# Two attention units per visit in a four-layer transformer stage, with shared PSUM banks

**Profile.** The page is one execution under the profiler, slowest core; times in us unless marked ns, Lnnn a source line. Parts: engine busy times, 40 slices in busy tenths (PEclk is TensorE's granted clock), DMA queues, the critical chain, the costliest instruction groups (busy, mean ns, idle before and its releaser), DMA issues. The chain is left out here.

```text
span 3414.9 us, 72217 instructions
## 1 busy us (share of the span) xinstructions
PE 3197.0 (94%) x19816; PEld 2266.9 (66%) x19816; DVE 2284.2 (67%) x7573; ACT 2030.8 (59%) x6319; POOL 1488.6 (44%) x2586
## 2 busy tenths in 40 slices
PE   6999999999999999999999999999998577799999
PEld 4666666666666666666666666666664322499998
DVE  4777777777777777777777777777775655533333
ACT  4666666666666666666666666666664443344443
POOL 5666666555555555455455554545553232000000
PEclk9999999999999999999999999999999799899999
DMA  2000000000000000000000000000000000000000
GB/s 52 8 7 7 7 7 7 1 20 1 0 1 0 0 0 1 21 1 0 0 1 0 1 2 1 0 0 0 1 0 4 0 0 25 1 10 9 9 9 12
DMA packets 23055, 19.54 MB, mean 6 GB/s; under 512 B 3768, under 2 KB 19760, under 8 KB 22832
## 3 DMA queue, kind: packets, MB, share of 16 engines
q1 hardware_dynamic: 20784, 13.10, 1.3%
q0 software_dynamic: 2048, 4.20, 0.8%
HBM read 13.09 MB, written 4.19 MB: 5 GB/s over the span
## 5 line engine op out<-in xcount | busy, mean ns | idle before, releaser
L449 POOL TENSOR_SCALAR lay_probs<-lay_probs,lay_inverse 128x256 f32<-128x256 f32 (+1 forms) x2048 | 939.6, 476 | 947.9 <-DVE lay_inverse L717 947.1
L898 ACT ACTIVATE lay_probs<-lay_probs,lay_least 128x256 f32<-128x256 f32 (+1 forms) x2048 | 905.2, 443 | 251.0 <-DVE lay_least L708 248.4
L708 DVE CUSTOM_DVE_ANT_0 lay_probs<-lay_ps_score,lay_mask 128x256 f32<-128x256 f32 (+1 forms) x2048 | 606.6, 351 | 399.8 <-PE lay_ps_score L507 335.1
L507 PEld LDWEIGHTS lay_ps_score<-lay_K,lay_Q 64*128 64x128 f32 x4096 | 352.5, 186 | 212.8 <-issue 174.9
L507 PE MATMUL lay_ps_score<-lay_K,lay_Q 64*128 64x256 f32 (+1 forms) x4096 | 472.9, 349 | 4.9 <-DVE lay_least L708 2.4
L421 POOL TENSOR_TENSOR lay_O_lo<-lay_O,lay_O_hi 128x512 fp32r<-128x512 f32 x256 | 348.1, 1360 | 192.3 <-ACT lay_O_hi L920 191.3
L722 DVE COPY lay_probsT<-lay_ps_turn 128x512 f32<-128x512 f32 x512 | 349.0, 682 | 65.5 <-PE lay_ps_turn L534 65.3
L898 ACT ACTIVATION_READ_ACCUMULATOR lay_probs<-lay_probs,lay_least 128x1 f32 x2048 | 383.1, 187 | 0.0
L884 ACT ACTIVATE lay_Q<-lay_ps_piece,lay_bias_qkv 128x512 f32<-128x512 f32 x256 | 174.4, 681 | 278.3 <-PE lay_ps_piece L474 278.3
L553 PE MATMUL lay_ps_head<-lay_probsT,lay_V 128*64 128x256 f32 x2048 | 335.4, 406 | 0.1
L1899 DVE SCALAR_TENSOR_TENSOR exp_total<-exp_ps_y,exp_route_now,exp_total 128x128 f32<-128x128 f32 x512 | 144.2, 344 | 272.0 <-PE exp_ps_y L1815 272.0
(11 more groups left out here) (289 smaller groups left out, 6390.1 us busy)
## 6 DMA issues: line engine op xcount, KB each, us to landing
out<-exp_total SPq DMA_DIRECT2D x16, 256.0 KB, 2.3
first_raw<-in_L_tok_W SPq DMA_DIRECT2D x8, 256.0 KB, 4.8
first_raw_q<-in_L_tok_Wq SPq DMA_DIRECT2D x4, 256.0 KB, 2.7
first_raw_k<-in_L_tok_Wk SPq DMA_DIRECT2D x4, 256.0 KB, 2.9
first_raw_v<-in_L_tok_Wv SPq DMA_DIRECT2D x4, 256.0 KB, 3.7
first_raw_o<-in_L_tok_Wo SPq DMA_DIRECT2D x4, 256.0 KB, 4.6
all_expert_w<-in_L_ffn_w SPq DMA_DIRECT2D x1, 1024.0 KB, 5.4
all_expert_w<-in_L_ffn_w SPq DMA_DIRECT2D x8, 128.0 KB, 4.7
```

Of the source, the lines that this page charges most:

```text
L449: gp.tensor_scalar(probs[k % 2][:, a:b], probs[k % 2][:, a:b], inverse[k % 2][:, q:q + 1], 1.0, ALU.mult, ALU.mult)\
L507: last = pe.matmul(score_ps[h][:, at:at + width], Q[rows, j, first:first + P], K[rows, j, s:s + width], start=True, stop=True)
L708: dve.tensor_tensor_reduce(out=probs[k % 2][:, a:b], in0=score_ps[h][:, own:own + width], in1=mask[:, 2 * P - width:2 * P], scale=SCALE, s ...
L898: act.activation(own, own, ACT.Exp, bias=least[k % 2][:, q:q + 1], scale=-1.0, accum_out=sums[k % 2][:, q:q + 1]).then_inc(exped, 1)
```

**Starting point.**

| what | us |
|---|---|
| median of 3 runs | 3417.2 (3410.84 to 3422.74) |
| profiled execution, its own time | 3416.69 |
| profiled execution, span of the trace | 3414.9 |
| TensorE busy | 3197.0 |
| VectorE busy | 2284.2 |
| ScalarE busy | 2030.8 |
| GpSimd busy | 1488.6 |

**Computes.**

```python
def layer(h, p):
    q = (h @ wq + bq_).reshape(b, s, H, K).transpose(0, 2, 1, 3)
    k = (h @ wk + bk_).reshape(b, s, H, K).transpose(0, 2, 1, 3)
    v = (h @ wv + bv_).reshape(b, s, H, K).transpose(0, 2, 1, 3)
    scores = jnp.einsum('bhqk,bhsk->bhqs', q, k) * scale
    scores = jnp.where(causal, -jnp.inf, scores)
    attn = jax.nn.softmax(scores, axis=-1)
    o = jnp.einsum('bhqs,bhsk->bhqk', attn, v)
    o = o.transpose(0, 2, 1, 3).reshape(b, s, H * K)
    h = h + (o @ wo + bo_)
    ff = jax.nn.relu(h @ w1 + b1_) @ w2 + b2_
    return (h + ff, None)
```

**Patch.** A visit is now to the two units of one head group. TensorE begins it with the values of the last group (both sequences), then takes the scores of both units, then a half of the output projection of the pair before or of the feed-forward sum of the pair two before, then piece, turn, piece, piece, turn, piece. Each unit of a visit has two PSUM banks of its own, in which its turned probabilities overwrite its scores. VectorE copies the heads out ahead of the masks, and masks both units before it inverts either. The low parts of the hidden layer move from VectorE to GpSimd, one V piece of four from ScalarE to VectorE, and the feed-forward sum comes one pair later.

```diff
-    SLOTS = {0: OWN, 1: [("v", 0), ("v", 1)], 2: [("k", 0), ("q", 0)], 3: [("v", 2), ("v", 3)],
-             4: [("k", 1), ("q", 1)], 5: [("f", 0), ("f", 1)], 6: [("f", 2), ("f", 3)], 7: [("k", 2), ("q", 2)]}
+    GROUPS = {0: OWN + [("v", 0), ("v", 1)], 1: [("k", 0), ("q", 0), ("v", 2), ("v", 3)],
+              2: [("f", 0), ("q", 1), ("f", 1), ("k", 1)], 3: [("f", 2), ("q", 2), ("f", 3), ("k", 2)]}
...
-        score_ps = [pool.bank(f"score{h}") for h in range(2)]
-        turn_ps = [pool.bank(f"turn{b}") for b in range(2)]
+        unit_ps = [[pool.bank(f"unit{u}{b}") for b in range(2)] for u in range(2)]
...
@@ GpSimd, pair @@
+                for j in range(JS):
+                    for k in (2 * j, 2 * j + 1):
+                        count = settled(gp, g * UNITS + (k + 1))
...
+                    if j > 0:
+                        O_lo_of(g * JS + (j - 1), j - 1)
+                    elif has_prev:
+                        O_lo_of(g * JS - 1, JS - 1)
+                    if has_prev and j >= 2:
+                        for n in (2 * j - 4, 2 * j - 3):
+                            hidden_lo_of(g - 1, n)
...
@@ TensorE, scores @@
-                if not (known(g, 0) and k == 0):
-                    pe.wait_ge(masked, unit * 4)
+                if not (known(g, 0) and k < 2):
+                    pe.wait_ge(turned_out[0], unit - 1)
+                    pe.wait_ge(turned_out[1], unit - 1)
...
@@ TensorE, values @@
+                pe.wait_ge(turned_out[1], g * UNITS + (2 * j + 2))
+                pe.wait_ge(turned_out[0], g * UNITS + (2 * j + 2))
+                for s in range(2):
...
@@ TensorE, pair @@
-                for k in range(UNITS):
-                    run = pieces_of(k, has_prev, has_next)
-                    scores(g, k, parity)
...
-                        piece(run[0], at, base, of_pair)
-                        at += 1
-                    if k > 0:
-                        turn(g, k - 1, embed and k <= 4)
...
+                for j in range(JS):
+                    if j > 0:
+                        values(g, j - 1, parity)
                     elif has_prev:
-                        turn(g - 1, UNITS - 1)
...
+                        values(g - 1, JS - 1, 1 - parity)
+                    scores(g, 2 * j, parity)
+                    scores(g, 2 * j + 1, parity)
+                    if j < 2 and has_prev:
+                        output_projection(g - 1, old_sets, [2 * j, 2 * j + 1])
+                    if j >= 2 and place not in ("start", "early"):
+                        feed_sum(g - 2, oldest_sets, [2 * j - 4, 2 * j - 3])
+                    at = run(GROUPS[j][0], at)
+                    turn(g, 2 * j, embed and j < 2)
+                    at = run(GROUPS[j][1], at)
+                    at = run(GROUPS[j][2], at)
+                    turn(g, 2 * j + 1, embed and j < 2)
+                    at = run(GROUPS[j][3], at)
...
@@ VectorE, pair @@
+                for j in range(JS):
+                    if j > 0:
+                        take_heads(g, j - 1)
                     elif has_prev:
-                        take_turned(g - 1, UNITS - 1)
...
+                        take_heads(g - 1, JS - 1)
+                    mask_scores(g, 2 * j)
+                    mask_scores(g, 2 * j + 1)
...
+                    invert(g, 2 * j)
+                    if j == 1 and has_prev:
+                        residual_1(g - 1)
+                    if j == 3 and has_oldest:
+                        residual_2(g - 2)
+                    invert(g, 2 * j + 1)
+                    at = take(GROUPS[j][0], at)
...
+                    take_turned(g, 2 * j)
+                    at = take(GROUPS[j][1], at)
...
+                    at = take(GROUPS[j][2], at)
...
+                    take_turned(g, 2 * j + 1)
+                    at = take(GROUPS[j][3], at)
...
@@ ScalarE, pair @@
+                for j in range(JS):
+                    if j > 0:
+                        take_heads(g, j - 1)
                     elif has_prev:
-                        take_turned(g - 1, UNITS - 1)
...
+                        take_heads(g - 1, JS - 1)
+                    exponentials(g, 2 * j)
+                    exponentials(g, 2 * j + 1)
...
+                    at = take(GROUPS[j][0], at)
+                    take_turned(g, 2 * j, embed and j < 2)
+                    at = take(GROUPS[j][1], at)
```

More of the change, by code:

```diff
@@ L255, in known, with present @@
         return isinstance(g, int) and g == value
-    def pieces_of(k, has_prev, has_next):
-        return [x for x in SLOTS[k] if x in OWN or (has_prev if x[0] == "f" else has_next)]
+    def present(kind, has_prev, has_next):
+        return kind in OWN or (has_prev if kind[0] == "f" else has_next)
     def pieces_by_place(has_prev, has_next):
-        return [x for k in range(UNITS) for x in pieces_of(k, has_prev, has_next)]
+        return [x for j in range(JS) for x in GROUPS[j] if present(x, has_prev, has_next)]
     def piece_base(g):
@@ L381, in stream @@
             pair(0, 0, "start", 0, embed=True)
-            with eng.Fori(0, PAIRS // 2 - 2) as r:
+            pair(0, 1, "early", 1, embed=True)
+            with eng.Fori(1, PAIRS // 2 - 1) as r:
+                pair(0, r * 2, "", 0, embed=True)
                 pair(0, r * 2 + 1, "", 1, embed=True)
-                pair(0, r * 2 + 2, "", 0, embed=True)
-            pair(0, PAIRS - 3, "", 1, embed=True)
             pair(0, PAIRS - 2, "", 0)
             pair(0, PAIRS - 1, "last", 1)
-            pair(1, PAIRS, "first", 0)
             with eng.Fori(1, L - 1) as layer:
-                with eng.Fori(0, PAIRS // 2 - 1) as r:
+                pair(layer, in_register(layer * PAIRS), "first", 0)
+                pair(layer, in_register(layer * PAIRS + 1), "second", 1)
+                with eng.Fori(1, PAIRS // 2 - 1) as r:
+                    pair(layer, in_register(layer * PAIRS + r * 2), "", 0)
                     pair(layer, in_register(layer * PAIRS + r * 2 + 1), "", 1)
-                    pair(layer, in_register(layer * PAIRS + r * 2 + 2), "", 0)
+                pair(layer, in_register(layer * PAIRS + PAIRS - 2), "", 0)
                 pair(layer, in_register(layer * PAIRS + PAIRS - 1), "last", 1)
-                pair(layer + 1, in_register(layer * PAIRS + PAIRS), "first", 0)
-            with eng.Fori(0, PAIRS // 2 - 1) as r:
+            pair(L - 1, TOTAL - PAIRS, "first", 0)
+            pair(L - 1, TOTAL - PAIRS + 1, "second", 1)
+            with eng.Fori(1, PAIRS // 2 - 1) as r:
+                pair(L - 1, in_register(r * 2 + (TOTAL - PAIRS)), "", 0)
                 pair(L - 1, in_register(r * 2 + (TOTAL - PAIRS + 1)), "", 1)
-                pair(L - 1, in_register(r * 2 + (TOTAL - PAIRS + 2)), "", 0)
+            pair(L - 1, TOTAL - 2, "", 0)
             pair(L - 1, TOTAL - 1, "end", 1)
@@ L441, in _, with hidden_lo_of @@
                 add_position(embedded, t)
+            def hidden_lo_of(g, n):
+                gp.wait_ge(hidden_hi_made, g * FS + (n + 1))
+                gp.tensor_tensor(hidden_lo[:, n, :], hidden[:, n % 2, :], hidden_hi[:, n, :].bitcast(F32),
+                                 ALU.subtract).then_inc(hidden_lo_made, 1)
             def pair(g, has_prev, gathers):
-                for k in range(UNITS):
[L445 to L460, removed]
@@ new lines, in pair @@
+                for j in range(JS):
+                    for k in (2 * j, 2 * j + 1):
+                        count = settled(gp, g * UNITS + (k + 1))
+                        gp.wait_ge(zeroed, 2)
+                        gp.wait_ge(inverted, count)
+                        for q, (a, b) in enumerate(PARTS):
+                            gp.tensor_scalar(probs[k % 2][:, a:b], probs[k % 2][:, a:b],
+                                             inverse[k % 2][:, q:q + 1], 1.0, ALU.mult, ALU.mult)\
+                              .then_inc(normed, 1)
+                    if j > 0:
[5 more added lines that the diff above has]
+                            hidden_lo_of(g - 1, n)
+                    if gathers and j >= 2:
+                        for t in (2 * j - 4, 2 * j - 3):
+                            add_position(g + 3, t)
+                    if gathers and 1 <= j < 3:
+                        for t in (2 * j - 2, 2 * j - 1):
+                            gp.wait_ge(turned, (g * UNITS + t) * 2 + 1)
+                            gather(g + 3, t)
@@ L467, in _ @@
             O_lo_of(TOTAL * JS - 1, JS - 1)
+            for n in range(FS):
+                hidden_lo_of(TOTAL - 1, n)
         @block.tensor
@@ L506, in scores @@
                         rows = slice(h * HEAD, (h + 1) * HEAD)
-                        last = pe.matmul(score_ps[h][:, at:at + width], Q[rows, j, first:first + P],
+                        last = pe.matmul(unit_ps[k % 2][h][:, at:at + width], Q[rows, j, first:first + P],
                                          K[rows, j, s:s + width], start=True, stop=True)
@@ L515, in turn @@
```

(201 more changed lines are left out.)

30 lines of the change are left out of this document (14 added, 16 removed).

**Outcome.** Run time went up by 6.0%.

The change makes the kernel slower: 3619.9 us (median of 4 runs, 3615.67 to 3624.24) against 3415.3 us, a ratio of 1.0597 (95% interval 1.0573 to 1.062). The forecast was 3530 us, with a range from 3390 to 3640.

A forecast was written before the change was run, and what follows sets the result against it. TensorE's own stream was taken as the bound. Per visit, 0.75 us gained against 1.2 us lost is net 0.45 us, 115 us in all: 3417 + 115 = 3532 us, predicted as 3530 us, range 3390 to 3640.

The forecast's parts named there:

- TensorE's own stream is the limit before: Transformer layers, kernel before: TensorE is busy 490 of every 500 us at full clock, so only its own stream counts.
- Fewer switches save 0.55 us a visit: TensorE: six wide-narrow switches a visit instead of eight, and turning no longer straight into values; gain estimated at 0.55 us.
- The first turn waits 0.9 us: TensorE before a visit's first turn: softmax chain of some 4.9 us against 4.0 us of work, a 0.9 us stall.
- ScalarE's rounding of the heads: Softmax chain of a visit: 4.7 us becomes some 4.9 us because ScalarE rounds the heads first.
- The last copy holds the values back by 0.3 us: End of a visit: the second unit's last copy out and VectorE's pieces delay the next values by some 0.3 us.
- Old waits that vanish: 0.2 us: TensorE, each visit: waits of the kernel before disappear, a gain put at 0.2 us.
- The forecast's strongest way to the other side: Softmax chain shortens to TensorE's filling work, waits under 0.4 us a visit, kernel near 3330 us; chance of faster 0.22.

**Why the prediction was right on the direction and short on the size.**

The main cause: the change turns a unit's probabilities in the visit that makes its scores, and begins that visit with the last group's values. That leaves 3.7 us of TensorE work between the first score and the first turn, against a softmax chain of 4.8 us through VectorE, ScalarE and GpSimd. With the scores put ahead of the values, and the copies of the heads moved to suit, the same matmuls took 3258.2 us; with the copies moved alone, 3595.6 us. With the copies moved, TensorE's order is thus worth 337 us, more than the whole loss of 205 us.

- "TensorE's own stream is the limit before": right. An undisturbed pair of sequences, one in which no engine came late, took 38.82 us before, 9.70 us for two units, with hardly a wait (0.4 us in the pair).
- "Fewer switches save 0.55 us a visit": right in kind, half the size. With the scores first, a visit of the same matmuls that waits for nothing takes 8.64 us, so the new order saves 1.06 us, some 0.1 of it the wait just named. I had counted eight switches between narrow and wide passes in two units; in the trace before there are nine on average, since two of the eight units have the output projection between turn and values. And I had priced the switches alone: two units' scores together take 1.51 us from start to start, where one unit's took 0.85, and their values 1.45, where one unit's took 0.80.
- "The first turn waits 0.9 us": nearly right, 1.08 us. The chain was forecast at 4.9 us and measured 4.77; TensorE's work was forecast at 4.0 us (its terms add up to 3.9) and measured 3.69, because I added the busy times of the scores (0.92 us a unit), which overlap. The 0.2 us that the forecast gave to ScalarE's rounding of the heads did not come: with that rounding moved behind the exponentials the turn came after the same 4.76 us.
- "The last copy holds the values back by 0.3 us": nearly right, 0.22 to 0.24 us in the visits read.
- Missed: the first turn itself waits between its halves. GpSimd scales the two narrow parts last, and the turn takes 0.89 us from start to start, where without waits it takes 0.57. With a little at the second turn, an undisturbed visit of 10.34 us waits 1.70 us (10.34 less 8.64), where I had 1.2.
- "Old waits that vanish: 0.2 us": wrong in sign. Disturbed pairs remained, and they cost more than before, 1.83 against 1.19 us in the mean pair. In both kernels VectorE's next instruction comes some 2.5 us late, with no wait behind it, about once per pass of a loop over two pairs: 24 times before, 15 times after. In the second and third layers a pair with such a stop took 39.9 us before, 1.1 us more than an undisturbed one, and 44.9 us after, 3.6 us more. A chain without slack passes on each delay: in one such pair TensorE waited 2.9 us for GpSimd, and after that idle time its granted clock was 0.50, the lower level of 1.2 GHz, for 5.6 us. Over 500 us of the later layers the clock was 0.98, where before it was 1.00; in most of the first layer it was 0.94, where before it was 0.99. Only in the last layer, where the changed kernel shows no such stop, did the disturbed pairs all but vanish: the mean pair took 39.8 us before, 1.0 more than an undisturbed one, and 41.5 us after, 0.2 more.

That gives, a visit: 1.70 us of new waits, less 1.06 us of saved work, is 0.64 us, about 163 us in all; with the disturbed pairs some 41 us more. The forecast had 0.45 us and 115 us. That the direction held, and that the total came within 90 us, is in part luck: the two undersized terms stand on opposite sides. The steps that failed are the saved switches, the waits inside the turn, and the old waits that were to vanish.

The forecast's strongest way to the other side, a chain no longer than what TensorE has to fill, is what the scores-first order does: not by a shorter chain (GpSimd starts 3.8 us after the scores in both) but by 1.5 us more work under it.

GpSimd's added work and the shared banks are not the main cause: the kernel with the scores first has both and takes 3258.2 us. With the hidden layer's low parts back on VectorE the first turn still came 4.76 us after the scores, and the kernel took 3727.3 us, because VectorE then copied the second turn out late. With one projection piece put ahead of the first turn the kernel took 3578.8 us: the wait shrank to 0.4 us, but the next piece then waited for a bank.

What stays open: why VectorE comes late there, and what lengthens the first layer. Its pairs without such a stop took 44.6 us, 3.2 more than an undisturbed one, and before 41.5 us, 2.7 more; GpSimd gathers token rows there, but no run took the gathers out. Nor does the new order cure the stops: with the scores first, a pair with one took 39.7 us in the second and third layers, where an undisturbed one took 35.2.

**What to carry to other kernels.**

When an order of work is changed to save start-up gaps, lay the dependent chain of one stage beside the work that the busiest engine has between the stage's two ends: where the chain is longer, the difference is paid in each round. Independent work belongs between the producer and the consumer, not ahead of the producer. Count TensorE's work from start to start and not by busy times, which overlap.

**What the hardware showed that was not expected.**

VectorE's subtraction for the low part of the pair's input took 0.72 us in the changed kernel and 1.63 us (mean) with the hidden layer's low parts back on VectorE, where it ran beside GpSimd's subtraction, which itself went from 1.29 to 1.45 us. By the Trainium skill, "SBUF — State Buffer", section "Who interferes with whom", a VectorE instruction with two SBUF inputs contends with a GpSimd instruction that reads SBUF. The trace agrees: both read two SBUF tensors, and each was longer where they met, 1.78 and 1.72 us in one visit of that run.

In the changed kernel VectorE stands once per pass of the two-pair loop, for 2.3 to 2.7 us with no releaser ahead of the heads: five times in the first layer, about every 92 us, and ten times in the second and third, about every 86 us. The kernel before shows the same stop ahead of the mask, in all four layers. Its turn came a unit later, and each stop cost it less. The change also runs three of the four loops in six passes instead of seven. From the waits of VectorE, before and after:

```profile
DVE lay_probs L708 <- issue: 61.7, 24, 2.8
```

```profile
DVE lay_O L740 <- issue: 37.9, 15, 2.7
```

By the Trainium skill, "Runtime: NRT & Kernel Launch", section "Instruction fetch mechanics", a taken branch to a target outside the fetched instructions stalls until they are fetched. The period fits, but the last layer of the changed kernel loops over two pairs too without such a stop; no run here separated the cause.
